# A recommendation tower on one core: eight tables picked in the first block, the last half turned first at the end, and ids in three runs with gaps

## The chip, the core and the metric

The kernel runs on one core of a Trainium2 chip. The metric is device time in microseconds of one execution. TensorE (PE) does the matrix products, VectorE (DVE) compares and subtracts, ScalarE (ACT) copies and applies relu, GpSimd (POOL) issues the gathers, and SyncE's queue (SP) issues the other DMAs.

## What is computed

2048 samples have 27 categorical ids each. Every id picks a row of 128 floats from its table. All 351 inner products between the 27 rows of a sample, with 16 dense values, go through three layers.

```python
e = jnp.stack([tbl_0[ids[:, 0]], ..., tbl_26[ids[:, 26]]], axis=1)   # 2048 x 27 x 128
z = einsum('bfd,bgd->bfg', e, e)[:, tril_i, tril_j]                  # 2048 x 351
h = concatenate([z, dense_ctx], axis=1)                              # 2048 x 367
h = maximum(h @ W_top1 + b_top1, 0.0)                                # 512
h = maximum(h @ W_top2 + b_top2, 0.0)                                # 256
y = h @ W_top3                                                       # 1
```

Ten tables have 1000 rows, eight have 1250, and nine more have 12500 or 125000.

## The kernel before

The samples are worked in 8 blocks of 256, each of two halves of 128. Embeddings reach the tile `emb_t` (feature along the partitions, one column per sample and table) in two ways.

- **Gathered tables (16).** GpSimd issues one indirect DMA per table and half (L370) into `emb`; a group of four tables is then transposed by TensorE (`turn(b, h, g)`, L388) into one of two PSUM banks `p_turn`, and ScalarE copies it to `emb_t` (L587).
- **Picked tables (11: ten of 1000 rows, one of 1250).** The tables lie in SBUF, 125 rows by 8 or 10 chunks, split in a high and a low part, since matmuls here read fp32r. VectorE compares the ids with the row number of a chunk and so makes a one-hot tile (L743, `make`), 512 wide for a bank of two tables. TensorE multiplies table parts by it (`pick(b, w)`, L404): four matmuls of 256 columns per chunk for two tables, two for one. Banks 0 to 4 have 8 chunks and two tables, bank 5 has 10 chunks and the table of 1250 rows. There are four one-hot slots, so VectorE is at most four chunks ahead. ScalarE copies a finished bank to `emb_t` (L581).

`grams(b, v)` (L419) makes the products of 64 samples, 64 matmuls of 27 x 27, four units v in a block; units 0 and 1 need half 0 turned, 2 and 3 half 1. ScalarE copies a unit into `gram` (L599). After the fourth, SP stores the grams in DRAM (L291, L292) and loads the pairs back as `z` (L232, `load_z`). ScalarE and VectorE split z in high and low (L611, L760), and `layer1`, `layer2` and `layer3` (L425, L446, L462) run on it, with the hidden layer split in the same way (L620, L623, L766).

Each engine's order is written out by hand in `first_step`, `step(b)` and `last_step`. A step of block b turns and multiplies block b, picks block b + 1 and runs the layers of block b - 1. `last_layers` runs the layers of block 7, with z loaded by three queues.

At the start SP loads the picked tables in 12 pieces of up to 512 KB through three buffers in `work` (L250, L251). ScalarE makes the high part (L572), VectorE the low part by a subtract (L749). Bank w of block 0 waits for its two pieces. Weights follow through the same buffers (L576, L754).

The host lays the picked tables' ids per block as plain runs of 256 or 512 and a DMA spreads them over the partitions (`ids_wide`, L240).

Of the kernel before, what the change touches and what calls it, by code (L numbers as in the profile page):

```python
# [8 lines left out]
D = 128  # L9
# [30 lines left out]

QUADS = 4
# [15 lines left out]

PIECES = [(n, 0, SMALL) for n in range(NS)] + [(NS, 0, SMALL), (NS, SMALL, LARGE - SMALL)]
STAGES = 3
W_PIECES = ZCHUNKS + 2  # L60
# [19 lines left out]
def dlrm_tower(nc, ids_g, ids_p, tables, dense_t, w1_pairs, w1_dense, b1, w2, b2, w3, out):  # L80
# [6 lines left out]
    with ctx:  # L87
# [9 lines left out]
        idx = sb("idx", [P, BLOCKS, HALVES, NG], i32)  # L97
# [36 lines left out]
        piece_in = [sem(f"piece_in{i}") for i in range(STAGES)]  # L134
        weight_in = [sem(f"weight_in{i}") for i in range(2)]
        vectors_in = sem("vectors_in")
        gathered = [[sem(f"gathered{h}{g}") for g in range(GROUPS)] for h in range(HALVES)]
        z_in = [sem(f"z_in{c}") for c in range(ZCHUNKS)]
# [39 lines left out]
        def chunk_no(b, w, c):  # L178

            return b * STEPS + FIRST[w] + c + 1  # L180
# [4 lines left out]
        def banks_copied(b, w):  # L185
            return b * PBANKS + w + 1

        def turns_done(b, h, g):
            return b * TURNS + h * GROUPS + g + 1
# [9 lines left out]
        def slot(i):  # L199
            n, _, chunks = PIECES[i]  # L200
            return work[0:ROWS, i % STAGES * SMALL * D:(i % STAGES * SMALL + chunks) * D]

# [34 lines left out]
        def _(sp):  # L237
            def load_wide(b, w):
                n = tables_of(w)
                sp.dma_start(ids_wide[:, w, 0:width(w)],  # L240
                             ids_p[b:b + 1, n[0]:n[-1] + 1].rearrange("o n s -> o (n s)")
                             .broadcast_to([P, width(w)])).then_inc(wide_in[w], 16)

            def load_piece(i):
                n, first, chunks = PIECES[i]
                if i >= STAGES:
                    sp.wait_ge(piece_split, i - STAGES + 1)
                rows = tables[PICKED[n]].rearrange("(p c) d -> p (c d)", p=ROWS)
                cols = slice(first * D, (first + chunks) * D)
                sp.dma_start(slot(i)[0:WIDE], rows[0:WIDE, cols]).then_inc(piece_in[i % STAGES], 16)  # L250
                sp.dma_start(slot(i)[WIDE:ROWS], rows[WIDE:ROWS, cols]).then_inc(piece_in[i % STAGES], 16)  # L251

            def load_weight(i):
                if i < 2:
                    sp.wait_ge(piece_split, NS)
                else:
                    sp.wait_ge(weight_split, i - 1)
# [42 lines left out]
            for i in range(STAGES):  # L300
                load_piece(i)
            load_wide(0, 1)
            for w in range(2, PBANKS):
                load_wide(0, w)
            load_piece(3)
            sp.dma_start(idx[:, 1:BLOCKS], ids_g[:, 1:BLOCKS]).then_inc(idx_in[1], 16)
            for i in range(4, len(PIECES)):
                load_piece(i)
                if i == 6:
                    wide_ahead(1, 0)  # L310
                if i == 8:
                    wide_ahead(1, 1)
# [4 lines left out]
            load_weight(0)  # L317
            load_weight(1)
            wide_ahead(1, 2)
            wide_ahead(1, 3)  # L320
            wide_ahead(1, 4)
            wide_ahead(1, 5)
            for i in range(2, W_PIECES):
                load_weight(i)
# [26 lines left out]
        def _(pool):  # L351
# [9 lines left out]
            for b in range(BLOCKS):  # L361
                if b < 2:
                    pool.wait_ge(idx_in[b], 16)
                for h in range(HALVES):
                    for g in range(GROUPS):
                        if b > 0:

                            pool.wait_ge(turned, turns_done(b - 1, h, g))
                        for n in range(g * GROUP, (g + 1) * GROUP):
                            pool.indirect_dma_start(  # L370
                                emb[:, h, n], None, tables[GATHERED[n]],
                                bass.IndirectOffsetOnAxis(idx[:, b, h, n:n + 1], 0),
                            ).then_inc(gathered[h][g], 16)
# [7 lines left out]
        def _(pe):  # L381
            def turn(b, h, g):
# [4 lines left out]
                for k in range(GROUP):  # L387
                    last = pe.transpose(p_turn[g % 2][:, k * P:(k + 1) * P], emb[:, h, g * GROUP + k], ident[:])  # L388
                last.then_inc(turned, 1)

            def pick(b, w, chunks=None):
                chunks = range(CHUNKS[w]) if chunks is None else chunks
                if b == 0:
                    pe.wait_ge(piece_split, min(2 * w + 2, len(PIECES)))
# [14 lines left out]
            def grams(b, v):  # L409
                h, part = v // 2, v % 2  # L410
                pe.wait_ge(turned_copied, turns_done(b, h, GROUPS - 1))
                pe.wait_ge(picked_copied, banks_copied(b, PBANKS - 1))
# [56 lines left out]
            def first_step():  # L469
                pick(0, 0)  # L470
                pick(0, 1)
                turn(0, 0, 0)
                turn(0, 0, 1)
                pick(0, 2)
                turn(0, 0, 2)
                pick(0, 3)
                turn(0, 0, 3)
                pick(0, 4)
                pick(0, 5)
# [10 lines left out]
                pick(1, 4)  # L490
                grams(0, 2)
                pick(1, 5, ahead)
                grams(0, 3)
                pick(1, 5, rest)

            def step(b):
# [7 lines left out]
                pick(b + 1, 1, late)  # L504
                grams(b, 0)
                pick(b + 1, 2, early)
                grams(b, 1)
                pick(b + 1, 2, late)
                pick(b + 1, 3, early)
                turn(b, 1, 0)  # L510
                pick(b + 1, 3, late)
                turn(b, 1, 1)
# [9 lines left out]
                layer3(b - 1)  # L522
                grams(b, 3)
                pick(b + 1, 5, rest)

            def last_step():
                for g in range(GROUPS):
                    turn(LAST, 0, g)
                grams(LAST, 0)
                grams(LAST, 1)  # L530
                layer1(LAST - 1, range(N1))
                turn(LAST, 1, 0)
                layer2(LAST - 1)
                turn(LAST, 1, 1)
                layer3(LAST - 1)
# [3 lines left out]
                grams(LAST, 3)  # L539

# [28 lines left out]
        def _(act):  # L569
            def high_of_piece(i):  # L570
                act.wait_ge(piece_in[i % STAGES], 32 * (i // STAGES + 1))
# [13 lines left out]
            def copy_turned(b, h, g):  # L585
                act.wait_ge(turned, turns_done(b, h, g))
                act.activation(embeddings(b % 2, g * GROUP, GROUP, h * P, P),  # L587
                               p_turn[g % 2][:].rearrange("p (k s) -> p s k", k=GROUP),
# [42 lines left out]
            def first_step():  # L631
                for i in range(0, 4):
                    high_of_piece(i)
                copy_picked(0, 0)
                high_of_piece(4)
                high_of_piece(5)
                copy_picked(0, 1)
                copy_turned(0, 0, 0)
# [5 lines left out]
                high_of_piece(8)  # L644
                high_of_piece(9)
                copy_picked(0, 3)
                copy_turned(0, 0, 3)
                high_of_piece(10)
                high_of_piece(11)
                copy_picked(0, 4)  # L650
                copy_picked(0, 5)
                copy_gram(0, 0)
                copy_picked(1, 0)
                high_of_weight(0)
                high_of_weight(1)
                copy_gram(0, 1)
                copy_picked(1, 1)
                copy_turned(0, 1, 0)
                copy_turned(0, 1, 1)
                high_of_weight(2)  # L660
                high_of_weight(3)
                copy_picked(1, 2)
                copy_turned(0, 1, 2)
                high_of_weight(4)
                copy_picked(1, 3)
                copy_turned(0, 1, 3)
                copy_picked(1, 4)
                copy_gram(0, 2)
                copy_gram(0, 3)
                copy_picked(1, 5)  # L670

            def step(b):
# [5 lines left out]
                copy_picked(b + 1, 1)  # L678
                copy_gram(b, 0)
                copy_gram(b, 1)  # L680
                copy_picked(b + 1, 2)
# [187 lines left out]
```

## Time and profile before

| | |
|---|---|
| time, median of 3 runs | 409.6 us (405.93 to 414.29) |
| the profiled execution | 409.18 us |
| its span | 407.4 us |
| mean granted clock of TensorE | 0.946 |
| TensorE busy | 338.3 us, 83% |
| GpSimd busy | 270.2 us, 66% |
| VectorE busy | 208.9 us, 51% |
| ScalarE busy | 157.4 us, 39% |
| chain of waits | TensorE 74%, VectorE 9%, ScalarE 5%, DMA 4% |

A busy share is a mean over stages with different limits, so the stretches below say more than the table. Matmuls are pipelined and overlap in the records: a merged row of 32 in 3.91 us says more than the mean of one.

### The profile page before, as it was taken

Reading aid. Unit: us, or ns where it says so; the run is one execution under the profiler, and the core shown is the slowest. Engines: PE = TensorE matmul, PEld = TensorE weight load, DVE = VectorE, ACT = ScalarE, POOL = GpSimd, SP = SyncE. Lnnn points to the kernel's source line nnn. Section 1 sums busy time; section 2 is a strip of 40 time slices with the busy share of each in tenths; the row PEclk is TensorE's granted clock in tenths of the full one; section 3 lists DMA queues with packets and bytes.
Section 4 is the critical chain, followed back from the end, with each engine's and each line's share of the span. In section 5 each row is a group of like instructions: output and inputs, shape, how many; then the busy total and the mean of one; then the engine's idle time right before and its main releaser. Section 6 shows DMA issues by size and latency. Waiting matters only on the chain.

```text
span 407.4 us, 14169 instructions
## 1 busy us (share of the span) xinstructions
PE 338.3 (83%) x6336; PEld 320.8 (79%) x6336; DVE 208.9 (51%) x485; ACT 157.4 (39%) x266; POOL 270.2 (66%) x268
## 2 busy tenths in 40 slices
PE   0577598799999999998999999999999899438336
PEld 0577588789899989997999899998999898337336
DVE  3677856858453845474547564666456642011011
ACT  2443423324262436342643255234533363215113
POOL 6877877777777777777777777777777777000020
PEclk9988998999999999999999999999999999859559
DMA  6879623436422642264325342443244223400310
GB/s 171 235 183 222 157 66 98 121 81 193 113 63 68 197 110 68 64 197 102 80 68 190 84 105 66 169 103 103 66 152 118 58 53 103 121 15 0 133 39 1
DMA packets 34022, 44.15 MB, mean 108 GB/s; under 512 B 18987, under 2 KB 26024, under 8 KB 33962
## 3 DMA queue, kind: packets, MB, share of 16 engines
q1 hardware_dynamic: 25122, 26.21, 22.6%
q0 software_dynamic: 8320, 16.91, 16.5%
q8 instruction: 50, 0.82, 0.8%
q10 hardware_dynamic: 520, 0.12, 0.1%
q14 instruction: 10, 0.08, 0.1%
HBM read 32.72 MB, written 10.49 MB: 106 GB/s over the span
## 4 chain that ended last, share of the span: by engine, by line
PE 74%; DVE 9%; ACT 5%; DMA 4%; SPq 3%; issue 3%; ACTq 1%
PE p_pick L404 39%; PE p_gram L419 13%; PE p_mlp L425 8%; PE p_mlp L446 5%; PE p_turn L388 5%; DVE onehot L743 3%; SPq L232 3%; DVE parts L749 3%; ACT emb_t L581 2%; DMA gram_dram<-work 2%; DVE z_parts L760 2%; DMA work<-in_tbl 2%; PE p_mlp L462 2%; ACTq L232 1%; PE p_pick L425 1%
## 5 line engine op out<-in xcount | busy, mean ns | idle before, releaser
L370 POOL DMA_INDIRECT emb<-in_tbl,idx x256 | 266.9, 1043 | 78.9 <-issue 77.7
L743 DVE TENSOR_SCALAR onehot<-ids_wide,row_no 125x512 fp32r<-125x512 uint16 (+1 forms) x400 | 168.8, 475 | 101.0 <-PE p_pick L404 95.7
L404 PE MATMUL p_pick<-onehot,parts 125*128 125x256 f32 x1280 | 169.5, 289 | 28.9 <-DVE parts L749 22.6
L404 PEld LDWEIGHTS p_pick<-onehot,parts 125*128 125x128 f32 x1280 | 158.1, 195 | 32.1 <-issue 13.5
L419 PE MATMUL p_gram<-emb_t 128*27 128x27 f32 x4096 | 59.1, 196 | 15.7 <-issue 8.8
L419 PEld LDWEIGHTS p_gram<-emb_t 128*27 128x27 f32 x4096 | 48.3, 106 | 26.5 <-issue 19.9
L581 ACT ACTIVATE emb_t<-p_pick 128x512 f32<-128x512 f32 (+1 forms) x48 | 41.3, 861 | 67.8 <-PE p_pick L404 67.8
L587 ACT ACTIVATE emb_t<-p_turn 128x512 f32<-128x512 f32 x64 | 46.2, 732 | 29.0 <-PE p_turn L388 26.5
L599 ACT ACTIVATE work<-p_gram 128x432 f32<-128x432 f32 x32 | 17.0, 532 | 83.5 <-PE p_gram L419 83.5
L425 PE MATMUL p_mlp<-z_parts,w_parts 117*128 117x256 f32 (+2 forms) x252 | 35.3, 297 | 6.9 <-DVE z_parts L760 6.9
L425 PEld LDWEIGHTS p_mlp<-z_parts,w_parts 117*128 117x128 f32 (+2 forms) x252 | 32.9, 202 | 7.0 <-DVE z_parts L760 7.0
L388 PE MATMUL p_turn<-ident,emb 128*128 128x128 f32 x256 | 37.9, 272 | 0.5 <-ACT emb_t L587 0.5
L766 DVE TENSOR_TENSOR hid_parts<-work,hid_parts 128x256 fp32r<-128x256 f32 x32 | 13.7, 427 | 38.2 <-ACT hid_parts L623 38.2
L388 PEld LDWEIGHTS p_turn<-ident,emb 128*128 128x128 f32 x256 | 29.2, 140 | 1.0 <-issue 0.8
L232 POOL DMA_DIRECT2D work<-gram_dram x4 | 2.4, 622 | 41.1 <-DMA gram_dram<-work 41.1
L760 DVE TENSOR_TENSOR z_parts<-work,z_parts 117x256 fp32r<-117x256 f32 (+2 forms) x24 | 9.0, 421 | 39.0 <-ACT z_parts L611 39.0
L404 PE MATMUL p_pick<-onehot,large_parts 125*128 125x256 f32 x160 | 24.1, 295 | 2.0 <-DVE large_parts L749 1.9
L404 PEld LDWEIGHTS p_pick<-onehot,large_parts 125*128 125x128 f32 x160 | 20.4, 188 | 3.6 <-DVE large_parts L749 2.1
L446 PE MATMUL p_mlp<-hid_parts,w_parts 128*128 128x256 f32 x168 | 21.3, 282 | 1.0 <-DVE hid_parts L766 1.0
L446 PEld LDWEIGHTS p_mlp<-hid_parts,w_parts 128*128 128x128 f32 x168 | 20.5, 188 | 1.3 <-DVE hid_parts L766 1.3
L572 ACT ACTIVATE parts<-work 125x1024 fp32r<-125x1024 f32 x10 | 10.6, 1058 | 24.8 <-DMA work<-in_tbl 24.8
L620 ACT ACTIVATE work<-p_mlp,b_sb 128x256 f32<-128x256 f32 x28 | 13.3, 474 | 6.4 <-PE p_mlp L425 5.1
(33 smaller groups left out, 93.6 us busy)
## 6 DMA issues: line engine op xcount, KB each, us to landing
gram_dram<-work SPq DMA_DIRECT2D x8, 864.0 KB, 3.8
work<-in_tbl SPq DMA_DIRECT2D x11, 480.0 KB
ids_wide<-in_ids_p SPq DMA_DIRECT2D x40, 128.0 KB, 3.4
emb<-in_tbl,idx POOLq DMA_INDIRECT x256, 2.6
gram_dram<-work SPq DMA_DIRECT2D x8, 416.0 KB
work<-gram_dram SPq DMA_DIRECT2D x88, 29.2 KB
work<-in_w_pairs SPq DMA_DIRECT2D x3, 234.0 KB
ids_wide<-in_ids_p SPq DMA_DIRECT2D x8, 64.0 KB
```

The source lines that it names most:

```text
L232: eng.dma_start(z[0:ZROWS, c, q * SPAN:(q + 1) * SPAN], pairs).then_inc(loaded, 16)
L370: pool.indirect_dma_start(emb[:, h, n], None, tables[GATHERED[n]], bass.IndirectOffsetOnAxis(idx[:, b, h, n:n + 1], 0),).then_inc(gathered ...
L388: last = pe.transpose(p_turn[g % 2][:, k * P:(k + 1) * P], emb[:, h, g * GROUP + k], ident[:])
L404: last = pe.matmul(p_pick[w % 2][:, cols], rows, onehot[:, hot, cols], start=c == 0 and part == 0 and n == tables_of(w)[0], stop=c == CHUN ...
L419: last = pe.matmul(p_gram[v % 2][32 * q:32 * q + F, k * F:(k + 1) * F], e, e, start=True, stop=True)
L425: last = pe.matmul(bank[:, 0:BLOCK], w1_parts[0:ZK[c], wp, c, n * P:(n + 1) * P], z_parts[0:ZK[c], zp, c], start=c == 0 and wp == zp == 0, ...
L446: last = pe.matmul(bank[:, 0:BLOCK], w2_parts[:, wp, n, m * P:(m + 1) * P], hid1_parts[:, hp, n], start=n == 0 and wp == hp == 0, stop=n = ...
L581: act.activation(embeddings(b % 2, NG + n[0], len(n), 0, BLOCK), p_pick[w % 2][:, 0:width(w)].rearrange("p (n s) -> p s n", s=BLOCK), ACT. ...
L587: act.activation(embeddings(b % 2, g * GROUP, GROUP, h * P, P), p_turn[g % 2][:].rearrange("p (k s) -> p s k", k=GROUP), ACT.Copy).then_in ...
L599: act.activation(columns, p_gram[v % 2][:, 0:FILL * F].rearrange("p (k f) -> p f k", f=F), ACT.Copy).then_inc(gram_copied, 1)
L743: dve.tensor_scalar(onehot[:, made % ONEHOTS, 0:width(w)], ids_wide[0:ROWS, w, 0:width(w)], row_no[0:ROWS, number:number + 1], None, ALU.i ...
L760: dve.tensor_tensor(z_parts[0:ZK[c], 1, c], z[0:ZK[c], c], z_parts[0:ZK[c], 0, c].bitcast(f32), ALU.subtract).then_inc(z_split, 1)
```

## The change

Three things change.

1. **The first block picks eight tables.** Block 0 has four banks (`PBANKS_0`). The other three picked tables are gathered for it (`EXTRA`): three more indirect DMAs a half into the first places of `emb`, after that half's first turn, and one more transpose group, `turn_extra`. Pieces 3 and 4 get buffers of their own in the second half of `emb`, so gathers of half 1 wait for five pieces split. Pieces 8 to 11 and the weights are split later, between the compares of block 1.
2. **Orders.** In the last step all turns and grams of block 7 come before the layers of block 6. In a step, bank 2 is picked whole, turn (b, 1, 0) comes ahead of the first grams, and the fourth grams unit comes last.
3. **Ids in three runs.** The host lays 513 (or 261) ids, padded, as three runs of 171 (87) with one spare word behind each. The compare reads the three runs and writes one run of 513 (261) words. A one-hot slot is 513 words long.

```diff
+RUNS = 3
+RUN = {2 * BLOCK: (171, 1), BLOCK: (87, 5)}
+PBANKS_0 = 4
+EXTRA = PLACES[NG + 2 * PBANKS_0:]
+SLOT = [0, 1, 2, 3, 4, 0, 1, 2, 0, 0, 0, 1]
...
-        ids_wide = sb("ids_wide", [P, PBANKS, 2 * BLOCK], u16)
+        ids_wide = sb("ids_wide", [P, PBANKS, RUNS, RUN[2 * BLOCK][0] + 1], u16)
-        onehot = sb("onehot", [ROWS, ONEHOTS, 2 * BLOCK], f32r)
+        onehot = sb("onehot", [ROWS, ONEHOTS, RUNS * RUN[2 * BLOCK][0]], f32r)
...
+            if SLOT[i] >= STAGES:
+                at = (SLOT[i] - STAGES) * SMALL
+                return emb[0:ROWS, 1, at:at + chunks].rearrange("p n d -> p (n d)")
...
+            for h in range(HALVES):
+                if h == 1:
+                    pool.wait_ge(piece_split, 5)
+                for n in range(NG):
+                    gather(0, h, n, n, gathered[h][n // GROUP])
+                pool.wait_ge(turned, turns_done(0, h, 0))
+                for k in range(len(EXTRA)):
+                    gather(0, h, F - len(EXTRA) + k, k, gathered_extra[h])
...
             def first_step():
+                for w in range(PBANKS_0):
+                    pick(0, w)
+                    turn(0, 0, w)
+                turn_extra(0)
                 grams(0, 0)
...
             def last_layers():
                 act.wait_ge(z_split, LAST * ZCHUNKS)
                 act.wait_ge(gram_stored, BLOCKS * 16)
                 act.wait_ge(wrap_stored, BLOCKS * 16)
                 load_pairs(act, LAST % 2, 1, z_in[1])
+                layer2_out(LAST - 1, 0)
+                layer2_out(LAST - 1, 1)
                 high_of_z(LAST)
...
-                    dve.tensor_scalar(onehot[:, made % ONEHOTS, 0:width(w)], ids_wide[0:ROWS, w, 0:width(w)],
+                    run, _ = RUN[width(w)]
+                    ids = bass.AP(ids_wide, w * RUNS * (RUN[2 * BLOCK][0] + 1),
+                                  [[PBANKS * RUNS * (RUN[2 * BLOCK][0] + 1), ROWS], [run + 1, RUNS], [1, run]])
+                    dve.tensor_scalar(onehot[:, made % ONEHOTS, 0:RUNS * run], ids,
```

VectorE between the grams of block 0 and step 1, before (`large_parts` is the table of 1250 rows, `w_parts` the weights):

```order
L743 TENSOR_SCALAR onehot<-ids_wide,row_no 125x256 x6
L743 TENSOR_SCALAR onehot<-ids_wide,row_no 125x512 x8
L754 TENSOR_TENSOR w_parts<-work,w_parts 117x512
L754 TENSOR_TENSOR w_parts<-work,w_parts 122x512
L743 TENSOR_SCALAR onehot<-ids_wide,row_no 125x512 x12
L754 TENSOR_TENSOR w_parts<-work,w_parts 128x512 x2
L743 TENSOR_SCALAR onehot<-ids_wide,row_no 125x512 x8
L754 TENSOR_TENSOR w_parts<-work,w_parts 128x512
L743 TENSOR_SCALAR onehot<-ids_wide,row_no 125x512 x12
L743 TENSOR_SCALAR onehot<-ids_wide,row_no 125x256 x10
L743 TENSOR_SCALAR onehot<-ids_wide,row_no 125x512 x28
```

The same place now, from the last compares of block 0:

```order
L795 TENSOR_SCALAR onehot<-ids_wide,row_no 125x513 x12
L801 TENSOR_TENSOR parts<-work,parts 125x1024
L795 TENSOR_SCALAR onehot<-ids_wide,row_no 125x513 x8
L801 TENSOR_TENSOR parts<-work,parts 125x1024
L795 TENSOR_SCALAR onehot<-ids_wide,row_no 125x513 x8
L801 TENSOR_TENSOR large_parts<-work,large_parts 125x1024
L801 TENSOR_TENSOR large_parts<-work,large_parts 125x256
...
L795 TENSOR_SCALAR onehot<-ids_wide,row_no 125x261 x6
L806 TENSOR_TENSOR w_parts<-work,w_parts 128x512
L795 TENSOR_SCALAR onehot<-ids_wide,row_no 125x513 x28
```

Four pieces moved in between the compares of block 1, and the last weight's subtract moved behind all of them, directly ahead of the compares of step 1.

TensorE in step 1, from the fourth turn to the first products of layer 1, before:

```order
L388 MATMUL p_turn<-ident,emb 128x128 x4
L404 MATMUL p_pick<-onehot,parts 128x256 x16
L419 MATMUL p_gram<-emb_t 27x27 x64
L404 MATMUL p_pick<-onehot,parts 128x256 x16
L419 MATMUL p_gram<-emb_t 27x27 x64
L404 MATMUL p_pick<-onehot,parts 128x256 x32
L388 MATMUL p_turn<-ident,emb 128x128 x4
L404 MATMUL p_pick<-onehot,parts 128x256 x16
L388 MATMUL p_turn<-ident,emb 128x128 x4
L425 MATMUL p_mlp<-z_parts,w_parts 128x256 x18
```

And now:

```order
L426 MATMUL p_turn<-ident,emb 128x128 x4
L450 MATMUL p_pick<-onehot,parts 128x256 x48
L426 MATMUL p_turn<-ident,emb 128x128 x4
L465 MATMUL p_gram<-emb_t 27x27 x64
L450 MATMUL p_pick<-onehot,parts 128x256 x16
L426 MATMUL p_turn<-ident,emb 128x128 x4
L450 MATMUL p_pick<-onehot,parts 128x256 x16
L465 MATMUL p_gram<-emb_t 27x27 x64
L471 MATMUL p_mlp<-z_parts,w_parts 128x256 x18
```

The 48 matmuls are the second half of bank 1 and all of bank 2; the two grams units stand on either side of bank 3.

TensorE in the last step, before:

```order
L388 MATMUL p_turn<-ident,emb 128x128 x16
L419 MATMUL p_gram<-emb_t 27x27 x128
L425 MATMUL p_mlp<-z_parts,w_parts 128x256 x36
L388 MATMUL p_turn<-ident,emb 128x128 x4
L446 MATMUL p_mlp<-hid_parts,w_parts 128x256 x24
L388 MATMUL p_turn<-ident,emb 128x128 x4
L462 MATMUL p_mlp<-w_sb,work 128x1 x4
L388 MATMUL p_turn<-ident,emb 128x128 x8
L419 MATMUL p_gram<-emb_t 27x27 x128
```

And now:

```order
L426 MATMUL p_turn<-ident,emb 128x128 x16
L465 MATMUL p_gram<-emb_t 27x27 x64
L426 MATMUL p_turn<-ident,emb 128x128 x8
L465 MATMUL p_gram<-emb_t 27x27 x64
L426 MATMUL p_turn<-ident,emb 128x128 x8
L465 MATMUL p_gram<-emb_t 27x27 x128
L471 MATMUL p_mlp<-z_parts,w_parts 128x256 x36
L492 MATMUL p_mlp<-hid_parts,w_parts 128x256 x24
L508 MATMUL p_mlp<-w_sb,work 128x1 x4
```

All turns and grams of block 7 stand ahead of the three layers of block 6.

## Rows read from the trace of the kernel before

**Rows 1.** The page's first line.
```profile
span 407.4 us, 14169 instructions
```
**Rows 2.** Stretches: PE, PEld, DVE, ACT, POOL busy; granted clock, DMA share, GB/s.
```profile
20.00:29.00 9.00, 6.41 (x40) 6.17 (x40) 6.87 (x11) 4.27 (x6) 7.15 (x7) 0.81 0.74 172
133.00:175.00 42.00, 40.95 (x793) 38.92 (x792) 24.14 (x59) 17.62 (x31) 32.50 (x32) 1.00 0.43 109
...
380.00:390.00 10.00, 1.51 (x107) 1.38 (x106) 0.00 (x0) 0.53 (x1) 1.45 (x3) 0.50 0.39 146
```
**Rows 3.** Groups by shape: busy us, mean ns of one | idle before, releasers.
```profile
L370 POOL DMA_INDIRECT emb<-in_tbl,idx x256 | 266.9, 1043 | 78.9 <-issue 77.7 <-DMA idx<-in_ids_g 1.2
...
L743 DVE TENSOR_SCALAR onehot<-ids_wide,row_no 125x512 fp32r<-125x512 uint16 x320 | 143.1, 500 | 54.8 <-PE p_pick L404 50.9 <-DMA ids_wide<-in_ids_p 3.7
...
L743 DVE TENSOR_SCALAR onehot<-ids_wide,row_no 125x256 fp32r<-125x256 uint16 x80 | 26.6, 373 | 46.2 <-PE p_pick L404 44.9
...
L749 DVE TENSOR_TENSOR parts<-work,parts 125x1024 fp32r<-125x1024 f32 x10 | 11.8, 1216 | 2.4 <-ACT parts L572 2.4
```
**Rows 4.** Timeline of TensorE, block 0: start, us, engine, line, [idle before].
```profile
12.62 5.29 PE L404 MATMUL p_pick<-onehot,parts 125*128 125x256 f32 x32 [12.62 <-DVE parts L749]
...
20.97 5.53 PE L404 MATMUL p_pick<-onehot,parts 125*128 125x256 f32 x32 [3.06 <-DVE parts L749]
...
44.54 3.92 PE L404 MATMUL p_pick<-onehot,parts 125*128 125x256 f32 x32 [2.50 <-DVE parts L749]
...
54.09 1.54 PE L419 MATMUL p_gram<-emb_t 128*27 128x27 f32 x128 [0.81 <-ACT emb_t L581]
```
**Rows 5.** Timeline of TensorE: step 1, a bank in mid-kernel, the last step.
```profile
91.15 0.60 PE L388 MATMUL p_turn<-ident,emb 128*128 128x128 f32 x4
...
234.36 3.91 PE L404 MATMUL p_pick<-onehot,parts 125*128 125x256 f32 x32
...
239.21 2.15 PE L404 MATMUL p_pick<-onehot,parts 125*128 125x256 f32 x16 [0.51 <-DVE onehot L743]
...
344.64 1.06 PE L388 MATMUL p_turn<-ident,emb 128*128 128x128 f32 x8
```
**Rows 6.** Timeline of VectorE: a pair of pieces, two weights, z's splits, compares.
```profile
26.94 2.35 DVE L749 TENSOR_TENSOR parts<-work,parts 125x1024 fp32r<-125x1024 f32 x2
...
71.01 1.29 DVE L754 TENSOR_TENSOR w_parts<-work,w_parts 128x512 fp32r<-128x512 f32 x2 [2.07 <-ACT w_parts L576]
...
237.66 1.10 DVE L760 TENSOR_TENSOR z_parts<-work,z_parts 117x256 fp32r<-117x256 f32 x3 [0.56 <-ACT z_parts L611]
238.68 3.25 DVE L743 TENSOR_SCALAR onehot<-ids_wide,row_no 125x512 fp32r<-125x512 uint16 x8
```
**Rows 7.** Timeline of GpSimd: first gather, three in mid-kernel, the last.
```profile
2.82 1.17 POOL L370 DMA_INDIRECT emb<-in_tbl,idx  x1 [1.17 <-DMA idx<-in_ids_g]
...
235.13 0.95 POOL L370 DMA_INDIRECT emb<-in_tbl,idx  x1 [0.30 <-issue]
...
240.77 1.28 POOL L370 DMA_INDIRECT emb<-in_tbl,idx  x1 [0.30 <-issue]
...
346.50 0.94 POOL L370 DMA_INDIRECT emb<-in_tbl,idx  x1 [0.30 <-issue]
```
**Rows 8.** Timeline of the end, all engines; SPq and ACTq are DMA issues.
```profile
344.17 0.37 SPq L291 DMA_DIRECT2D gram_dram<-work  x1
...
347.91 7.30 SPq L232 DMA_DIRECT2D work<-gram_dram  x8
...
362.73 6.53 PE L425 MATMUL p_mlp<-z_parts,w_parts 117*128 117x256 f32 x36 [6.87 <-DVE z_parts L760]
...
370.25 0.42 DVE L766 TENSOR_TENSOR hid_parts<-work,hid_parts 128x256 fp32r<-128x256 f32 x1 [0.65 <-ACT hid_parts L623]
...
387.97 4.14 ACTq L232 DMA_DIRECT2D work<-gram_dram  x4
...
393.15 1.65 PE L425 MATMUL p_pick<-z_parts,w_parts 117*128 117x256 f32 x6 [10.87 <-DVE z_parts L760]
```

More of the change, by code:

```diff
@@ L59 @@
 STAGES = 3
+SLOT = [0, 1, 2, 3, 4, 0, 1, 2, 0, 0, 0, 1]
+BEFORE = [SLOT[:i].count(slot) for i, slot in enumerate(SLOT)]
+FREED = [max([j + 1 for j in range(i) if SLOT[j] == slot], default=0) for i, slot in enumerate(SLOT)]
 W_PIECES = ZCHUNKS + 2
@@ L137, in dlrm_tower @@
         gathered = [[sem(f"gathered{h}{g}") for g in range(GROUPS)] for h in range(HALVES)]
+        gathered_extra = [sem(f"gathered_extra{h}") for h in range(HALVES)]
         z_in = [sem(f"z_in{c}") for c in range(ZCHUNKS)]
@@ L359, in _, with gather @@
                                pattern=[[-1, P]], channel_multiplier=1).then_inc(ident_made, 1)
-            for b in range(BLOCKS):
-                if b < 2:
-                    pool.wait_ge(idx_in[b], 16)
+            def gather(b, h, place, slot, landed):
+                f = PLACES[place]
+                at = place if place < NG else NG + EXTRA.index(f)
+                pool.indirect_dma_start(
+                    emb[:, h, slot], None, tables[f], bass.IndirectOffsetOnAxis(idx[:, b, h, at:at + 1], 0),
+                ).then_inc(landed, 16)
+            pool.wait_ge(idx_in[0], 16)
+            for h in range(HALVES):
[6 more added lines that the diff above has]
+                    gather(0, h, F - len(EXTRA) + k, k, gathered_extra[h])
+            pool.wait_ge(idx_in[1], 16)
+            for b in range(1, BLOCKS):
                 for h in range(HALVES):
                     for g in range(GROUPS):
-                        if b > 0:
-                            pool.wait_ge(turned, turns_done(b - 1, h, g))
+                        pool.wait_ge(turned, last_turn(0, h) if b == 1 else turns_done(b - 1, h, g))
                         for n in range(g * GROUP, (g + 1) * GROUP):
[L370 to L373, printed above, removed]
+                            gather(b, h, n, n, gathered[h][g])
             pool.wait_ge(z_split, LAST * ZCHUNKS)
@@ L387, in turn, with turn_extra @@
                 for k in range(GROUP):
-                    last = pe.transpose(p_turn[g % 2][:, k * P:(k + 1) * P], emb[:, h, g * GROUP + k], ident[:])
+                    last = pe.transpose(p_turn[r % 2][:, k * P:(k + 1) * P], emb[:, h, g * GROUP + k], ident[:])
+                last.then_inc(turned, 1)
+            def turn_extra(h):
+                pe.wait_ge(gathered_extra[h], 16 * len(EXTRA))
+                r = last_turn(0, h)
+                pe.wait_ge(turned_copied, r - 2)
+                for k in range(len(EXTRA)):
+                    last = pe.transpose(p_turn[r % 2][:, k * P:(k + 1) * P], emb[:, h, k], ident[:])
                 last.then_inc(turned, 1)
@@ L490, in first_step @@
                 pick(1, 4)
+                turn_extra(1)
+                pick(1, 5, ahead)
                 grams(0, 2)
-                pick(1, 5, ahead)
+                pick(1, 5, rest)
                 grams(0, 3)
-                pick(1, 5, rest)
             def step(b):
@@ L529, in last_step @@
                 grams(LAST, 0)
+                turn(LAST, 1, 0)
+                turn(LAST, 1, 1)
                 grams(LAST, 1)
[L531 to L535, printed above, removed]
                 turn(LAST, 1, 2)
@@ L631, in first_step @@
             def first_step():
-                for i in range(0, 4):
-                    high_of_piece(i)
+                high_of_piece(0)
+                high_of_piece(1)
+                high_of_piece(2)
+                high_of_piece(3)
                 copy_picked(0, 0)
+                copy_turned(0, 0, 0)
                 high_of_piece(4)
@@ L714, in last_step @@
                 copy_gram(LAST, 3)
+                high_of_z(LAST - 1)
+                for n in range(N1):
+                    layer1_out(LAST - 1, n)
             def last_layers():
```

192 lines of the change are left out of this document (98 added, 94 removed).

## The prediction

> **What bounds the kernel now.** The page comes first: the span is 407.4 us [rows 1], and its chain of waits gives 74% to TensorE. The profiled execution took 409.18 us, 1.8 us more than its span and 0.4 us under the median of 409.6. All sums below are made against this execution.
>
> The table of stretches divides the span in three. In the middle TensorE is busy 40.95 of 42 us [rows 2]. The first and last stretches are different: in 20 to 29 us it is busy 6.41 of 9 at a granted clock of 0.81, and in 380 to 390 us only 1.51 of 10 [rows 2].
>
> The start: TensorE's four full banks of block 0 begin at 12.62, 20.97, ... and 44.54 us, and the first grams at 54.09 [rows 4]. So a bank takes 8 us where its 32 matmuls need 3.9: each waits for two tables to be split, which is 2.35 us of VectorE for a pair [rows 6].
>
> The middle: step 1 begins with a turn at 91.15 us and the last step at 344.64 [rows 5], six steps between, 42.2 us each. VectorE has slack there. The only wait of size for it in a step is 0.51 us before the second half of bank 3, behind the three splits of z [rows 5, 6]. GpSimd is nearly as long as TensorE: its 256 gathers start at 2.82 and end at 347.4 us, 1.346 us apart, with only the 0.30 us of issue between them [rows 7]. It never waits for a buffer.
>
> The end: the last step begins at 344.64 (call it S). The stored grams of block 6 come back with load issues that last from 347.91 to 360.6, their layers start at 362.73, only then come the turns and grams of the last half, and the layers of block 7 start at 393.15 after 10.87 us of waiting [rows 8]. From there 14.3 us to the end of the span.
>
> **The compare.** One compare of 512 takes 500 ns, one of 256 takes 373 [rows 3]: 0.50 ns per column. A subtract takes 1216 ns for 1024 columns [rows 3], and two of 1024 take 2.35 us together, so they start 1.13 us apart; two of 512 take 1.29 us, so the one of 688 ns starts the next after 0.61 [rows 6]. That is 1.02 ns per column. Compares now run at two columns a cycle, subtracts at one. Eight compares in 3.25 us [rows 6] less the 0.48 of the last are 0.40 us apart.
>
> After the change the source is three runs of 171 with a word between them, and the output is one run of 513. Whether that still goes at two columns a cycle no row shows. Bounds for the distance of two compares: below, 0.40 as now; above, 0.40 plus 512 x 0.52 ns = 0.67, with the 0.61 of a subtract of 512 just under it. Every compare that runs at two columns has a source and an output of the same shape, and here they differ for the first time, so I take one column: 0.64 us, the middle of 0.61 and 0.67, with 0.69 until the first is ready, and 0.40 for the short ones (0.61 less 256 x 1.02 ns is 0.35, and a little for the scalar).
>
> The Trainium skill (VectorE: DVE Perf Modes, section What auto-detection actually checks) says that the two-port mode wants the outermost non-unit dimensions of source and destination both even, or equal. By it 3 against 513 drops to one element a cycle and the whole comes to the 403 us below; by the other reading of the rows, two columns as now, it would be 395. The trace agrees as far as it goes: equal shapes of 512 run at 0.50 ns per column.
>
> What the slower compare gives to GpSimd: gathers beside compares take up to 1.28 us, others 0.94 or 0.95 [rows 7]; the mean is 1.043 [rows 3]. Without the slow ones two gathers start 1.245 us apart and not 1.346, and 262 of them fit in 326 us where 256 took 345. The gain counts only where GpSimd is the bound.
>
> The Trainium skill (SBUF — State Buffer, section SBUF: two separate sides) says that a two-port operation of VectorE locks GpSimd out of the port through which it writes DMA descriptors. If that held for each slow gather, the one-column compare would free all of them: 19 us of GpSimd, none of it in the 403, since TensorE is later. The 1.28 beside 0.94 agrees.
>
> **The first block.** Removed: 18 compares and 52 matmuls of block 0, and four pieces of table from its path. Added: 6 gathers, 6 transposes, 2 copies. Two more piece buffers lie in the second half of emb, so pieces 3 and 4 load at once. What is left is VectorE: a bank is 2.35 of splitting, 8 x 0.64 = 5.1 of compares and about 0.8 until the first matmuls free a slot of the ring of four, so 8.2 us, as now. Banks start at 12.6, 20.9, 29.1, 37.3; the fourth ends near 42. Behind the last bank one copy of ScalarE costs 0.81 us now [rows 4]; three in a row I put at 2.2, so the grams start at 44.3. They were at 54.1.
>
> GpSimd now waits twice. Ahead of half 1 it waits for five pieces split, at about 22 us, while it still gathers half 0 until 28: nothing is lost. Ahead of the extras of half 1 it waits for that half's first turn, about 53.5; behind it stand the gathers of block 1, which then run from about 57 to 77, and their turns start at 83. Covered by 3 us.
>
> From the grams on VectorE sets the pace. It must make 50 compares of block 1, split four pieces and five weights. After a wait for the grams it has at about 46.5: 36 x 0.64 + 10 x 0.40 + 3.85 for the pieces (three at 1.13 to 1.22, one short) + 2.6 for four weights = 33.5, so it ends at 80.0. The last five matmul groups and the last grams unit lie behind it: 83. Step 1 starts at 83 rather than 91.15. But the split of weight 4 now stands behind the last gram copy on ScalarE (83.7, 84.3) and ahead of the ring on VectorE (85.0). The first bank of step 1 finds the ring empty: +3.7 us.
>
> **A step.** TensorE's work without waits is 42.2 - 0.5 = 41.7 us. A group of four matmuls takes 0.47 (32 in 3.91 [rows 5]), a turn 0.40. The step now opens with 24 such groups and four turns, 12.9 us. With a full ring, the fifth compare starts at 0.87 and is ready at 1.56, the 24th at 1.56 + 19 x 0.64 = 13.7, and its matmuls end at 14.2: **+1.3**. In bank 3, z's splits come after the first grams: a gram copy, three highs and the last low, about 2.3 us (the three lows span 1.10 [rows 6]); then four compares, 0.69 + 3 x 0.64; the bank ends 1.25 late, where 0.5 was paid before: **+0.75 net**. In bank 4 the splits of hidden layer 1 leave 0.5: **+0.5**. The large bank, layers and grams cover the rest. A step is 41.7 + 1.3 + 1.25 + 0.5 = 44.8 us, or 44.0 at a pace of 0.61 and 45.6 at 0.67. The move of the turn and grams adds nothing of its own.
>
> S is then 83 + 3.7 + 6 x 44.8 = 355.5.
>
> **The end.** The last grams unit now ends each step, so the store of block 6 goes 1.15 us later against S (it went 0.5 before S [rows 8]). Its loads end at S + 17.2, the layers start at S + 19.3 (18.1 now) and the hidden splits end about S + 27 (S + 26.0 now [rows 8]). The grams of block 7 are done by S + 14; their store waits behind SP's loads to S + 17.3 and lands 3.8 later (348.0 less 344.2 now [rows 8]). ScalarE's own four loads stand behind its work on layer 1, S + 25.7 to 29.8 (4.14 us of issue [rows 8]); then two relus, z's highs, and the last layers start at S + 32.5 where they start at S + 48.5 now. With 14.3 behind that, less about 0.9 of slow clock, the end is S + 45.9: **16.9 us off**. These layers were hidden by nothing, so this part depends least on anything else.
>
> Sum: 355.5 + 45.9 = 401.4, plus 1.8 = **403 us**. Against now: start -8, step 1 +3.7, six steps +15.5, end -17, together -6.
>
> **The rivals.**
> Compares at two a cycle still. Steps would be 42.2 or less, but then GpSimd bounds: 2.8 + 261 x 1.346 + a wait of 3.6 for the first turn of half 1 = 357.7, landed 360.5; then turn, copy and two grams to 366, and 26.6 behind them: 393, with 1.8 **395 us**. For it: no row shows a one-column compare. Against: counts of 3 and 513 cannot be paired. 12%.
>
> The slower compare is covered. At a pace of 0.58 the 24th is ready at 12.6, step 44.8 becomes 43.0, step 1 starts at 81, and all ends at **390 us**. For it: the 0.40 may hold waiting for GpSimd that goes away. Against: 0.61 of the subtract. 13%.
>
> Odd words. Every second slot of onehot now begins at an odd word, for VectorE's writes and TensorE's reads. If those compares cost 0.75, the mean pace is 0.70: opening 2.5, bank 3 1.45, bank 4 0.7, so 46.4 a step, and start and step 1 add 5: 403 + 10 + 4 = **417 us**, slower. It decides from a mean pace of about 0.70. No row shows an odd start of a long stream. 15%.
>
> **How the numbers follow.** My forecast, one column a cycle at 0.61 to 0.67, has 60% and its own range 397 to 410. A measurement of this kernel can tell about 2% (8 us) from no change, so faster begins at 401.4: 17 of the 60, and 43 the same. With 12 and 13, faster is 0.42. Of the odd-word case 12 are slower and 3 the same: same 0.46, slower 0.12. The range goes to 390 and 416.
>
> **What would show it.** The compare of 513 at about 0.7 us each; gathers at 0.95 with none at 1.28; first grams near 44, step 1 near 83, steps of 44.8 with TensorE waiting for onehot in the third bank; last layers 32 us into the last step. The forecast is wrong if compares stay at 0.5 us, if steps stay at 42, or if the start takes no less than 91 us.

## The result, and the profile after

The changed kernel takes 413.14 us, median of 20 runs (410.06 to 416.16), against 409.3 us for the kernel before (20 runs). The ratio is 1.0098, with a 95% interval of 1.0067 to 1.0129: about 1% slower, clear of noise but under the 2% that the prediction asks of a change, where 403 us and 1.5% faster was forecast. The profiled execution took 413.68 us, its span is 411.8.

The kernel before runs anywhere from 404 to 415 us, in a faster and a slower group of times, so ratios of a few runs have wide intervals; the traces below tell the variants apart better than the medians.

The groups of instructions by shape, for the compares and the gathers of the changed kernel, answer to [rows 3]:

```profile
L390 POOL DMA_INDIRECT emb<-in_tbl,idx x262 | 253.5, 967 | 107.3 <-issue 75.9 <-PE p_turn L426 30.3 <-DMA idx<-in_ids_g 1.1
L795 DVE TENSOR_SCALAR onehot<-ids_wide,row_no 125x513 fp32r<-125x513 uint16 x312 | 208.7, 739 | 14.9 <-PE p_pick L450 10.1 <-DMA ids_wide<-in_ids_p 3.6 <-issue 0.3
...
L795 DVE TENSOR_SCALAR onehot<-ids_wide,row_no 125x261 fp32r<-125x261 uint16 x70 | 29.3, 477 | 28.1 <-PE p_pick L450 27.5
```

The compare went from 500 to 739 ns. The gathers are faster (967 against 1043 ns), but now they wait 30.3 us for buffers: GpSimd is ahead of TensorE, so its speed buys nothing.

The timeline of TensorE at the start of the grams of block 0, of steps 1, 2, 3 and 4 and of the last one (start, duration), against [rows 4, 5]:

```profile
46.75 1.60 PE L465 MATMUL p_gram<-emb_t 128*27 128x27 f32 x128 [1.16 <-ACT emb_t L634]
...
91.58 0.66 PE L426 MATMUL p_turn<-ident,emb 128*128 128x128 f32 x4
...
142.31 0.66 PE L426 MATMUL p_turn<-ident,emb 128*128 128x128 f32 x4
...
187.74 0.66 PE L426 MATMUL p_turn<-ident,emb 128*128 128x128 f32 x4
...
232.20 0.66 PE L426 MATMUL p_turn<-ident,emb 128*128 128x128 f32 x4
...
366.13 1.09 PE L426 MATMUL p_turn<-ident,emb 128*128 128x128 f32 x8
```

The grams come 7.3 us earlier than before, step 1 not earlier at all (91.58 against 91.15). Step 1 lasts 50.7 us, the five others 44.8 on average, against 42.2. The last step begins 21.5 us later than before, and the span ends 45.7 us behind it where it took 62.8.

The stretches, with the columns of [rows 2]:

```profile
22.00:31.00 9.00, 6.25 (x37) 6.02 (x38) 7.78 (x10) 4.32 (x5) 6.87 (x8) 0.81 0.83 204
187.00:232.00 45.00, 44.05 (x877) 40.44 (x870) 33.81 (x60) 18.31 (x32) 30.35 (x32) 1.00 0.36 103
380.00:390.00 10.00, 6.48 (x150) 6.30 (x150) 1.73 (x5) 3.34 (x8) 1.17 (x2) 0.66 0.44 157
```

In mid-kernel VectorE is busy 33.8 of 45 us where it was 24.1 of 42. TensorE shows 44 of 45 as busy. Short waits between matmuls stand inside its merged rows: the 48 matmuls in a row near the head of a step last 7.49 us here and 5.71 with plain ids in the same order. The two rows, this kernel's first, then that of the run of both orders below:

```profile
239.95 7.49 PE L450 MATMUL p_pick<-onehot,parts 125*128 125x256 f32 x48
```

```profile
95.54 5.71 PE L404 MATMUL p_pick<-onehot,parts 125*128 125x256 f32 x48
```

The empty stretch near the end has filled from 1.51 to 6.48 us.

The timeline of the end, all engines, answers to [rows 8]:

```profile
370.36 7.56 SPq L257 DMA_DIRECT2D work<-gram_dram  x8
...
385.11 5.94 PE L471 MATMUL p_mlp<-z_parts,w_parts 117*128 117x256 f32 x36 [2.79 <-DVE z_parts L812]
...
391.67 3.88 ACTq L257 DMA_DIRECT2D work<-gram_dram  x4
...
398.13 1.37 PE L471 MATMUL p_pick<-z_parts,w_parts 117*128 117x256 f32 x6 [0.58 <-DVE z_parts L812]
```

The layers of block 6 begin 19.0 us into the last step, and those of block 7 at 32.0 us, after 0.58 us of waiting in place of 10.87.

### The profile page after: what moved, and what is told of

Read it like the earlier page. It is cut to its first block, busy times and chain, and to the rows that moved or that the text cites. A ratio compares the mean times of both kernels' runs of the same rounds, so it can differ in the third digit from the quotient of the medians.

```text
span 411.8 us, 14062 instructions
## 1 busy us (share of the span) xinstructions
PE 356.3 (87%) x6290; PEld 325.6 (79%) x6290; DVE 276.1 (67%) x467; ACT 157.5 (38%) x266; POOL 256.7 (62%) x274
## 4 chain that ended last, share of the span: by engine, by line
PE 71%; DVE 11%; DMA 6%; ACT 4%; SPq 4%; issue 4%; ACTq 1%
PE p_pick L450 39%; PE p_gram L465 11%; PE p_mlp L471 8%; DVE onehot L795 6%; PE p_turn L426 5%; PE p_mlp L492 4%; DMA emb<-in_tbl 3%; SPq L257 3%; DVE parts L801 2%; DMA work<-in_tbl 2%; PE p_mlp L508 2%; DVE z_parts L812 2%; ACTq L257 1%; ACT work L646 1%; DMA gram_dram<-work 1%
## 5 line engine op out<-in xcount | busy, mean ns | idle before, releaser
L390 POOL DMA_INDIRECT emb<-in_tbl,idx x262 | 253.5, 967 | 107.3 <-issue 75.9
L795 DVE TENSOR_SCALAR onehot<-ids_wide,row_no 125x513 fp32r<-125x513 uint16 (+1 forms) x382 | 237.1, 691 | 43.0 <-PE p_pick L450 37.6
L450 PE MATMUL p_pick<-onehot,parts 125*128 125x256 f32 x1248 | 191.1, 303 | 31.1 <-DVE parts L801 22.3
L450 PEld LDWEIGHTS p_pick<-onehot,parts 125*128 125x128 f32 x1248 | 167.0, 197 | 47.8 <-issue 19.0
L621 ACT ACTIVATE emb_t<-p_pick 128x512 f32<-128x512 f32 (+1 forms) x46 | 39.8, 866 | 114.3 <-PE p_pick L450 114.3
L465 PE MATMUL p_gram<-emb_t 128*27 128x27 f32 x4096 | 53.1, 195 | 11.3 <-issue 5.5
L465 PEld LDWEIGHTS p_gram<-emb_t 128*27 128x27 f32 x4096 | 44.5, 106 | 21.3 <-issue 13.3
L627 ACT ACTIVATE emb_t<-p_turn 128x512 f32<-128x512 f32 x64 | 45.7, 725 | 39.5 <-PE p_turn L426 36.5
L426 PE MATMUL p_turn<-ident,emb 128*128 128x128 f32 x256 | 39.1, 278 | 0.5 <-ACT emb_t L627 0.5
L450 PEld LDWEIGHTS p_pick<-onehot,large_parts 125*128 125x128 f32 x140 | 19.4, 198 | 5.5 <-DVE onehot L795 2.8
L670 ACT ACTIVATE hid_parts<-work 128x256 fp32r<-128x256 f32 x32 | 13.4, 418 | 1.0
```

Source lines behind the costliest of these rows:

```text
L390: pool.indirect_dma_start(emb[:, h, slot], None, tables[f], bass.IndirectOffsetOnAxis(idx[:, b, h, at:at + 1], 0),).then_inc(landed, 16)
L426: last = pe.transpose(p_turn[r % 2][:, k * P:(k + 1) * P], emb[:, h, g * GROUP + k], ident[:])
L450: last = pe.matmul(p_pick[w % 2][:, cols], rows, onehot[:, hot, cols], start=c == 0 and part == 0 and n == tables_of(w)[0], stop=c == CHUN ...
L465: last = pe.matmul(p_gram[v % 2][32 * q:32 * q + F, k * F:(k + 1) * F], e, e, start=True, stop=True)
L621: act.activation(embeddings(b % 2, NG + n[0], len(n), 0, BLOCK), p_pick[w % 2][:, 0:width(w)].rearrange("p (n s) -> p s n", s=BLOCK), ACT. ...
L795: dve.tensor_scalar(onehot[:, made % ONEHOTS, 0:RUNS * run], ids, row_no[0:ROWS, number:number + 1], None, ALU.is_equal)\
```

## The experiments

### The compare alone, and why it is slow

**Plain ids again** in the changed kernel.

```diff
-RUNS = 3
-RUN = {2 * BLOCK: (171, 1), BLOCK: (87, 5)}
+RUNS = 1
+RUN = {2 * BLOCK: (512, 0), BLOCK: (256, 0)}
```

> The changed kernel with the ids as one plain run again (512 and 256 compared into 512 and 256); everything else kept. Theory (the one-column compare is what eats the gain of the other two parts): compares back at about 0.50 us, gathers beside them at up to 1.28 us again, the first grams near 42 us, step 1 well before 91.6, and GpSimd becomes the bound with its last gather near 357 us; about 395 us, ratio to the kernel before about 0.965. Rival (the first block gives nothing whatever the compare costs, because its pieces and weights are loaded one behind another): step 1 still starts at about 90 us, and the time is about 393 to 398 only through the end, so the time alone does not tell them apart, the start of step 1 does.

Measured: 398.1 us, ratio 0.974 (0.963 to 0.985). Compares are back at 507 ns and gathers at 1054. Step 1 begins at 81.71 us, 9.9 earlier than with gaps, so the rival falls: the first block does gain when the compare is fast. GpSimd is the bound at the end, as the theory had it. The timeline of TensorE in this run's last step:

```profile
346.53 1.03 PE L426 MATMUL p_turn<-ident,emb 128*128 128x128 f32 x4 [2.76 <-DMA emb<-in_tbl,idx]
350.18 1.12 PE L426 MATMUL p_turn<-ident,emb 128*128 128x128 f32 x4 [2.61 <-DMA emb<-in_tbl,idx]
...
355.11 0.66 PE L426 MATMUL p_turn<-ident,emb 128*128 128x128 f32 x4 [1.53 <-DMA emb<-in_tbl,idx]
360.05 1.12 PE L426 MATMUL p_turn<-ident,emb 128*128 128x128 f32 x4 [4.28 <-DMA emb<-in_tbl,idx]
```

Each of the four turns of half 1 waits for its gathers, 11.2 us together; the last gather starts at 357.57. This is the rival of the prediction that had 395 us, seen with the compare it asks for: it put the last gather at 357.7.

**One run of 513 into one run of 513:** odd slots, equal counts.

```diff
-RUNS = 3
-RUN = {2 * BLOCK: (171, 1), BLOCK: (87, 5)}
+RUNS = 1
+RUN = {2 * BLOCK: (513, 1), BLOCK: (261, 5)}
```

> The changed kernel with the ids as one run of 513 (261) compared into one run of 513 (261): the one-hot slots still begin at odd words every second time, only the three runs and their gaps are gone. Theory (what makes the compare slow is that 3 and 513 differ, so two streams cannot be made): equal odd counts still go at two columns, compares at 0.50 us and the time of the run with plain ids, 398 us, ratio about 0.973. Rival (odd word starts or an odd count are what slow it): compares at 0.6 to 0.74 us and about 413 us.

**Four runs of 128 with gaps into one of 512:** gaps, even counts.

```diff
-RUNS = 3
-RUN = {2 * BLOCK: (171, 1), BLOCK: (87, 5)}
+RUNS = 4
+RUN = {2 * BLOCK: (128, 0), BLOCK: (64, 0)}
```

> The changed kernel with the ids in four runs of 128 (64) with a word between them, compared into one run of 512 (256): gaps, but even counts on both sides. Theory: 4 and 512 are both even, the compare stays at 0.50 us, 398 us. Rival (any gap in the source makes it one column): 0.74 us and about 412 us.

The groups of the two runs, first the run of 513, then the four runs of 128:

```profile
L795 DVE TENSOR_SCALAR onehot<-ids_wide,row_no 125x513 fp32r<-125x513 uint16 x312 | 143.3, 507 | 31.8 <-PE p_pick L450 27.7 <-DMA ids_wide<-in_ids_p 3.8
```

```profile
L795 DVE TENSOR_SCALAR onehot<-ids_wide,row_no 125x512 fp32r<-125x512 uint16 x312 | 143.1, 507 | 32.1 <-PE p_pick L450 27.9 <-DMA ids_wide<-in_ids_p 4.0
```

Both stay at 507 ns; the times are 397.96 us (ratio 0.983, 0.976 to 0.989) and 398.48 (one run), those of plain ids. So gaps between four even runs, an odd count of 513 on both sides, and a slot that begins at an odd word cost nothing. What costs goes with 3 runs against 513. One rival is left: a run of 171 is itself odd, and three runs of an even length were not tried. The Trainium skill (VectorE: DVE Perf Modes, section What auto-detection actually checks) wants the outermost counts of source and destination both even or equal for the two-port mode. All four shapes that ran agree: 512 to 512, 513 to 513 and 4 to 512 at 507 ns, 3 to 513 at 739.

### The three parts, each on its own

**The end alone** on the kernel before: `last_step` on TensorE and ScalarE, and `last_layers` on ScalarE, taken from the changed kernel.

```diff
             def last_step():
                 for g in range(GROUPS):
                     turn(LAST, 0, g)
                 grams(LAST, 0)
+                turn(LAST, 1, 0)
+                turn(LAST, 1, 1)
                 grams(LAST, 1)
-                layer1(LAST - 1, range(N1))
...
+                layer1(LAST - 1, range(N1))
+                layer2(LAST - 1)
+                layer3(LAST - 1)
```

> The kernel before with only the order of the last step and last layers changed. Theory: the last step starts where it did (344.6 us) and the span ends 45 to 46 us later in place of 62.8, so about 391 to 392 us, ratio about 0.957. Rival (the last gathers hold the last half, since they now are needed some 15 us earlier): turns of half 1 wait for gathers that land near 350, and 3 to 5 us of the gain go, about 396 us.

Measured: 393.25 us, ratio 0.964 (0.953 to 0.975), the best time of all. The last gather starts at 346.16 us, and no turn waits for one. The rival falls. On another chip the same kernel gave 397.63 us:

> The kernel before with only the last step's order changed, once more, to stand on one chip beside the version with the first block of eight tables. Theory: 393 us again, with 2.5 to 3.5 us less than the plain version of the same call, since only 256 gathers stand in GpSimd's queue in place of 262. Rival: the two are equal within 1 us and the first block of eight tables neither gains nor costs.

Its ratio there is 0.970 (0.957 to 0.982), the same within the intervals. Beside it ran a version with the first block of eight tables and plain ids (below), at 397.09: equal within 1 us, so the second expectation's theory of 2.5 to 3.5 us fell and its rival held.

**The end and the order of the steps:**

```diff
                 pick(b + 1, 1, late)
+                pick(b + 1, 2)
+                turn(b, 1, 0)
                 grams(b, 0)
...
+                pick(b + 1, 5, rest)
                 grams(b, 3)
-                pick(b + 1, 5, rest)
```

> The kernel before with the new order of the last step and also that of the middle steps; first block and ids as before. Theory: with a two-column compare the new order of a step neither gains nor loses, steps of 42.2 us and the time of the run with the last step alone, within 2 us. Rival (the order itself costs, since 24 chunks come in a row and z's splits delay bank 3): steps 0.5 to 1 us longer and the time 3 to 6 us over that run.

Measured: 397.27 us, ratio 0.975 (0.963 to 0.987), 4.0 us over the end alone, measured beside it. The intervals overlap, but the profiled executions lean to the rival too: the steps are 42.2 us apart with the end alone and 42.9 here. In one of the six steps the second half of bank 3 waits 3.29 us for VectorE:

```profile
235.37 3.79 PE L404 MATMUL p_pick<-onehot,parts 125*128 125x256 f32 x16 [3.29 <-DVE onehot L742]
```

In front of these compares stand the splits of z, and the last of them waits for ScalarE, which waits 2.49 us for the dense rows to be loaded. With the end alone this wait is 0.42 to 0.51 us in every step. The span is still only 2.3 us longer, since step 1 starts at 88.31 in place of 91.40. The new orders cannot have done that: up to step 1 the two programs are the same. In this execution the banks of block 0 from the second on start 6.8 us apart, where the kernel before has 8.4 twice, and TensorE's granted clock from 12 to 54 us was 1.00, against 0.92 with the end alone and in the kernel before.

**The same with the gaps:** the three runs, the slots of 513 and the compare that reads them are added.

> The kernel before with both new orders and the three runs with gaps; the first block as before. Theory: one-column compares at 0.74 us, gathers at 0.95, steps of 44.5 us, step 1 a few us after 91, the end 46 us behind the last step: about 411 us. Against the changed kernel this run differs only by the first block of eight tables, so its time less 413 is what that block gives with this compare; theory says 0 to 3 us, my prediction had said 8.

Measured: 423.6 us, ratio 1.033 (1.017 to 1.049), where 411 was expected. Against the run above, which has plain ids, the compare costs 26.3 us. Two rows of the timeline of TensorE, the first turn of step 1, first with plain ids, then with gaps:

```profile
88.31 0.60 PE L388 MATMUL p_turn<-ident,emb 128*128 128x128 f32 x4
```

```profile
101.94 0.60 PE L390 MATMUL p_turn<-ident,emb 128*128 128x128 f32 x4
```

13.6 us of the 26 are gone before step 1: this is what the expectation and the prediction had too small. Some 3 us of the 13.6 are the early start of the run with plain ids; against the 91.40 of the end alone it is 10.5. The rest of the 26 is the steps, 45.4 us apart. Against the changed kernel (1.0098) this run lacks only the first block of eight tables, and step 1 starts 10.4 us later, at 101.94 against 91.58. That is what the first block gives with the slow compare, and the expectation's 0 to 3 us fell.

**The gaps alone** on the kernel before.

> The kernel before with the three runs with gaps alone. Theory: the price of the one-column compare in the old orders: step 1 starts 10 to 14 us later (101.9 against 88.3 in the pair with the new orders), steps of 44.5 us or more, and nothing at the end: about 435 us, ratio 1.06. Rival (the old orders suit the slow compare as well as the new ones, or better): 430 us or less.

Measured: 437.07 us, ratio 1.074 (1.061 to 1.087). Step 1 begins at 101.47 us and the last step at 373.15, so the steps are 45.3 us apart. The rival falls.

### The wait behind weight 4

```diff
                 copy_gram(0, 2)
+                high_of_weight(4)
                 copy_picked(1, 5)
                 copy_gram(0, 3)
-                high_of_weight(4)
```

> The changed kernel with one ScalarE instruction moved: the high part of weight 4 is made right after the third gram copy of block 0 instead of behind the fourth. Theory (the ring of one-hot slots is empty at the start of step 1 because weight 4's subtract stands ahead of it, 6.5 us of waiting on VectorE): VectorE waits less than 1 us there, step 1 still starts near 91 us, and lasts about 46.5 us in place of 50.8; time 409 us. Rival (step 1 is long for another reason, the gathers or z's loads): VectorE's wait goes but step 1 stays near 50 us and the time at 413.

Measured: 408.77 us, ratio 1.0084 (1.0053 to 1.0114). The median is 4.4 us under the changed kernel's, but the ratio hardly differs from its 1.0098, as the kernel before was faster beside this run (median 406.71 us against 409.3). The times alone leave the size of the gain open. The trace shows the step: VectorE's subtract, first in the changed kernel, then in this one.

```profile
92.79 0.69 DVE L806 TENSOR_TENSOR w_parts<-work,w_parts 128x512 fp32r<-128x512 f32 x1 [6.48 <-ACT w_parts L616]
```

```profile
86.32 0.69 DVE L806 TENSOR_TENSOR w_parts<-work,w_parts 128x512 fp32r<-128x512 f32 x1
```

The wait of 6.48 us is gone, step 1 starts at 91.32 and step 2 at 136.73, so step 1 lasts 45.4 us in place of 50.7. The span falls from 411.8 to 405.3. The theory holds for the wait and for step 1.

### A version put together

**First block, new end, old order of steps, weight 4's high moved, gaps for banks 4 and 5 only.**

```diff
+GAPPED = (4, 5)
...
+                    if w not in GAPPED:
+                        run = width(w)
+                        ids = bass.AP(ids_wide, w * RUNS * (RUN[2 * BLOCK][0] + 1),
+                                      [[PBANKS * RUNS * (RUN[2 * BLOCK][0] + 1), ROWS], [1, run]])
```

> A version put together from what the runs showed: first block of eight tables, the new last step, the old order of the middle steps, weight 4's high moved, and three runs with gaps for banks 4 and 5 only, so 18 of 50 compares of a block run at one column and 32 at two. Theory: the slow compares lie where VectorE has slack, so steps stay near 42.5 us; GpSimd's gathers beside them are no longer slowed, its pace falls by about a third of 0.1 us, and the last gather comes near 349 us instead of 354; step 1 near 81 us; about 388 to 391 us, faster than the kernel with only the last step changed (393). Rival (GpSimd is still the bound, since banks 0 to 3 slow it as before): turns of the last step wait for gathers as in the run with plain ids, 395 to 398 us.

**The same with plain ids in every bank.**

> As the mixed version, but with plain ids in every bank. It differs from it by the gaps of banks 4 and 5 alone. Theory: GpSimd bounds, its last gather near 353 us, turns of the last half wait for gathers, 396 us, 2 us over the mixed version; so the gaps are worth having where VectorE has slack. Rival: the mixed version's steps were slower by what its gathers were faster, and this one is equal to it or better, 392 to 394 us.

Measured: 393.95 us, ratio 0.971 (0.961 to 0.982), for the first, and 397.09 us, ratio 0.972 (0.962 to 0.981), for the second. The last gather starts at 353.36 us in the first and at 356.53 in the second: earlier with the gaps, as the theory has it, but both some 4 us later than expected. The first version missed its 388 to 391 us: step 1 begins at 86.26 us, not near 81, its steps are 43.3 us apart, and one turn of the last step waits 1.37 us for a gather. The ratios are alike and the two ran on different chips, so that the gaps of two banks pay is not shown. Both beat the kernel before; neither is shown to beat the end alone.

## Why the prediction was wrong, point by point

The forecast was 403 us and the profiled execution took 413.68. Of its terms:

- **The compare**: right. It fell from the pace of two columns to that of one. 739 ns each; four in a row span 2.71 us, so they start 0.66 us apart (2.71 less 0.74, over 3) where 0.64 was taken.
- **The gathers**: right. 245 of 262 take 0.94 or 0.95 us, and no gain comes from it, since TensorE is later.
- **A step**: 44.8 us forecast, 44.8 measured from step 2 to the last (366.13 - 142.31 = 223.8 over five). The sum is right, and partly by luck, as its terms are off both ways. From the first turn of a step to the first turn of half 1, step 4 takes 15.1 us, against 12.8 for step 1 of the run of both orders with plain ids: 2.3 more where 1.3 was forecast. Its bank 3 with the grams on either side is 0.8 over the same work without waits, where 1.25 was forecast; bank 4 is about 0.6 over, where 0.5 was. And a step without waits is nearer 41.0 us (41.44 less 0.48 of waiting in that run's step 1) than 41.7.
- **The end**: right. 45.9 us behind the last step forecast, 45.7 measured. Alone on the kernel before it is worth 16 us of span (407.4 to 391.4), where 16.9 was forecast.
- **The start**: this is the step that failed. Forecast were grams at 44.3, step 1 at 83 and an excess of 3.7 us in step 1. Measured are 46.75, 91.58 and 5.9. That is 8.6 us up to step 1 and 2.2 in it, together 10.8 us, the whole miss. The prediction had named the sign itself: a start that takes no less than 91 us.

First the banks of block 0. The prediction gave each 8.2 us, with starts at 12.6, 20.9, 29.1 and 37.3. The first starts at 12.55, and the others so:

```profile
22.03 5.61 PE L450 MATMUL p_pick<-onehot,parts 125*128 125x256 f32 x32 [3.36 <-DVE parts L801]
...
30.79 4.30 PE L450 MATMUL p_pick<-onehot,parts 125*128 125x256 f32 x32 [2.72 <-DVE parts L801]
...
39.24 5.59 PE L450 MATMUL p_pick<-onehot,parts 125*128 125x256 f32 x32 [3.70 <-DVE parts L801]
```

They are 8.9 us apart on average, and with the fourth 1.9 us late the grams come 2.4 us late. With plain ids the same banks start at 12.37, 20.37, 27.04 and 33.72, and the grams at 39.69.

Where the 8.6 us to step 1 went can be read in the timeline of VectorE, which sets the pace there:

```profile
49.08 2.71 DVE L795 TENSOR_SCALAR onehot<-ids_wide,row_no 125x513 fp32r<-125x513 uint16 x4 [3.03 <-PE p_pick L450]
...
72.96 6.89 DVE L795 TENSOR_SCALAR onehot<-ids_wide,row_no 125x513 fp32r<-125x513 uint16 x12
80.93 1.29 DVE L806 TENSOR_TENSOR w_parts<-work,w_parts 128x512 fp32r<-128x512 f32 x2 [1.08 <-ACT w_parts L616]
82.14 2.05 DVE L795 TENSOR_SCALAR onehot<-ids_wide,row_no 125x261 fp32r<-125x261 uint16 x5
85.83 0.48 DVE L795 TENSOR_SCALAR onehot<-ids_wide,row_no 125x261 fp32r<-125x261 uint16 x1 [1.64 <-PE p_pick L450]
```

I let the long run of work begin at 46.5 us; it begins at 49.08, behind a full ring and those late grams: 2.6. I gave it 33.5 us without a gap; it has 3.1 us of waits (1.08 for weights whose high part ScalarE makes only behind the copy of bank 4, 1.64 for a free slot, 0.41 for two pieces) and 34.1 of work: 3.7. And from the last compare to step 1 stand 5.3 us, not 3.0: 2.3. A chain that alternates between three engines was costed as one engine's sum.

The rest is the excess of step 1: 3.7 us were forecast for weight 4, and moving it took off 5.3. The first bank there waits 2.04 us for a one-hot tile, and its first 16 matmuls then take 3.50 us where later ones take 2.15; the granted clock in that stretch, 94.28 to 97.78 us, was 0.56. The sum had no term for that slow clock.

What the sum hid is the price of the compare there. With the old first block step 1 comes 10 to 14 us later with gaps (101.94 and 101.47) than without (88.31 to 91.40). With the new one it comes 7 to 10 us later (91.58 against 81.71, 83.69 and 84.13 in the three runs with a fast compare). So the new first block does earn something like its 8 us: 10.4 with this compare, 4 to 10 with the fast one, as far as single traces tell. The gaps spend it. In the whole kernel the gaps cost 15 us (413.1 against 398.1), the end gives 16, and the first block decides little: 10 us with the slow compare, nothing that shows with the fast one, where six more gathers stand in front of the last half.

Of the rivals, two columns was wrong of this kernel but right as a mechanism, as the run with plain ids shows (398 against 395). The covered compare (390 us) fell: it asked for a pace of 0.58 us and steps of 43.0, and the pace is 0.66. The odd-word rival is refuted by the run of 513, at 507 ns. The slower kernel that it foretold came all the same, through the start.

## What to carry to other kernels

An operand's shape can take VectorE's two-column mode away: 3 rows of 171 against one run of 513 cost 46% per compare (739 against 507 ns). Freeing another engine by that can pay only while that engine is the bound and VectorE has slack in every burst, not on average. In a start-up stretch where engines hand work to each other in turn, cost every handover: the sum of the busiest engine's work was 3.7 us short in its own stretch, and step 1 came 8.6 us late. And an order change at the end, where TensorE stood idle, was worth more than either of the other two parts.

## What the runs showed of the hardware that I had not expected

Source and output may differ in their runs without harm: four runs of 128 with gaps compared into one run of 512 kept 507 ns, and equal odd counts of 513, with every second slot at an odd word, kept it as well.
